# Turning the gathered rows of a feed forward on VectorE in 32 by 32 blocks instead of on TensorE

## The chip, the cores and the metric

The kernel runs on one core of one Trainium2 chip. The metric is the device time of one execution in microseconds (us). A core has TensorE (PE in the profile; PEld is its weight load), VectorE (DVE), ScalarE (ACT), GpSimd (POOL) and SyncE (SP). Each works through its own instructions in order and waits for the others on semaphores.

## The reference, cut to what matters

One layer of a graph network (8 heads of attention over 100,000 edges between 6250 nodes of 256 features) is followed by a feed forward with 8 experts. Only the second part is touched:

```python
x = x + _L0_gnn_ref(_layernorm(x), ...)          # graph attention
h = _layernorm(x)                                 # 6250 x 256
idx = argmax(softmax(h @ gate_w + gate_b))        # one expert for each row
C = ceil(1.25 * 6250 / 8)                         # 977 places in each expert
buf[idx, pos] = h                                 # 8 x 977 x 256, rows in order of arrival
hmid = relu(buf @ w1 + b1)                        # 256 -> 1024
ybuf = hmid @ w2 + b2                             # 1024 -> 256
x = x + nan_to_num(ybuf[idx, pos] * prob)
```

Everything is float32.

## The kernel before

The graph attention, the gate and the places of the rows come first. The feed forward (from line 1554) starts some 1291 us into the execution and is the last stage.

The 977 places of an expert are worked in two chunks, of 512 and of 465 rows, so there are 16 chunks (`NI`). A chunk is 4 tiles (`MT`) of 128 rows. For chunk t:

- GpSimd gathers its rows from HBM by indirect DMA into `xe` (`fetch`, up to three chunks ahead), and later writes the finished rows into the output by indirect DMA (`scatter`).
- ScalarE normalizes them into `xnb`, 4 instructions of 128 by 256 (`norm`, line 1684). After two tiles and after four it counts `k_x` up.
- The rows must become columns, since TensorE sums over the partition axis. TensorE turns 8 blocks of 128 by 128 into two PSUM banks (`turn`, line 1649), VectorE copies each bank into `xT` (`copy_xt`, line 1717, two copies of 128 by 512 in a chunk) and counts `m_xt` up.
- TensorE multiplies by w1 (`up`, line 1659): 8 groups of 128 hidden features, in 4 PSUM banks in turn. ScalarE adds the bias and clips each group into `h1` (`relu`, line 1698).
- TensorE multiplies by w2 (`down`, line 1670), tile by tile, into two PSUM banks in turn; tile m starts only when VectorE has read tile m-2 of the chunk (`m_yo`). It begins when all 8 groups of `relu` are done (`m_relu`).
- VectorE finishes each tile with 8 instructions in a chain (`finish` and `weigh_y`, lines 1730 to 1755): bias, weight, replacement of values that are not numbers, residual.

`xnb`, `xT`, `h1` and `yo` have two buffers each.

The order on each engine is written out by hand with a helper `slots`, which runs a list of (lag, function) in every slot s, for chunk s - lag: 4 slots straight, then a loop over bodies of 4 slots, then the rest straight.

```python
slots(pe, NI, 4, [(1, up), (0, turn), (1, down)])
slots(act, NI, 4, [(1, relu(range(RF))), (0, norm), (1, relu(range(RF, FC)))])
slots(dve, NI, 4, [(0, copy_xt), (1, finish)])
```

So TensorE turns chunk s between `up` and `down` of chunk s-1; ScalarE normalizes chunk s between the fifth and the sixth `relu` of chunk s-1; VectorE copies chunk s and then finishes chunk s-1. For the first chunk nothing stands between `norm`, `turn`, `copy_xt` and `up`.

Of the kernel before, what the change touches and what calls it, by code (L numbers as in the profile page):

```python
# [17 lines left out]
P = 128  # L18
# [26 lines left out]
def wait_for(eng, sem, count):  # L45

    if isinstance(count, int) and count <= 0:
        return
    eng.wait_ge(sem, count)
# [41 lines left out]
def build(nc, x, ed, srcw, dstp, W, att_s, att_d, bias, ln_s, ln_b, gate_w, gate_b, w1, b1, w2, b2, out):  # L91
# [26 lines left out]
    KD = D // P  # L118
# [13 lines left out]
    with ExitStack() as ctx:  # L132
# [6 lines left out]
        bank = [ctx.enter_context(nc.psum_tensor(f"bank{i}", [P, 512], F32)) for i in range(8)]  # L139
# [12 lines left out]
        ident = sb("ident", [P, P])  # L152
# [939 lines left out]
        MT = CH // P  # L1092
# [5 lines left out]
        xnb = [acc[:, oe + i * MT * D:oe + (i + 1) * MT * D].rearrange("p (m d) -> p m d", m=MT) for i in range(2)]  # L1098
# [8 lines left out]
        with ExitStack() as c3:  # L1107
# [38 lines left out]
            o = 3 * 512  # L1146
# [13 lines left out]
            o = 2048 + 2 * D  # L1160
# [393 lines left out]
        with ExitStack() as c4:  # L1554
            def sem4(name):
                return ctx.enter_context(nc.semaphore(name))

            NI = 2 * NX
            used = [CH, CAP - CH]
            last_m = used[1] - (MT - 1) * P  # L1560
            assert 0 < last_m <= P
# [20 lines left out]
            s_oc = sem4("s_oc")  # L1582
            k_x = sem4("k_x")
            s_out = [sem4(f"s_out{i}") for i in range(4)]
            m_t, m_th, m_xt, m_h, m_relu, m_y, m_yo, m_z = (sem4("m_" + n) for n in "t th xt h relu y yo z".split())
            k_w, k_b, k_n, k_c, k_p, k_q, k_o = (sem4("k_" + n) for n in "w b n c p q o".split())
            block = c4.enter_context(nc.Block())

# [50 lines left out]

            @block.tensor  # L1640
            def _(pe):
                def turn(t, r, n):
                    for half in range(2):
                        pe.wait_ge(k_x, 2 * t + half + 1)
                        wait_for(pe, m_xt, 2 * t + half - 1)
                        for m in range(MT // 2):
                            for k in range(KD):
                                c = half * (MT // 2) + m
                                mm = pe.transpose(bank[half][:, k * 256 + m * P:k * 256 + (m + 1) * P],  # L1649
                                                  xnb[r % 2][:, c, k * P:(k + 1) * P], ident[:, :])  # L1650
                        mm.then_inc(m_t if half == 1 else m_th, 1)

                def up(t, r, n):
                    pe.wait_ge(m_xt, 2 * t + 2)
                    pe.wait_ge(s_wt[r // 2], 32 * (n + 1))
                    for c in range(FC):
                        wait_for(pe, m_relu, FC * t + c - 3)
                        for k in range(KD):
                            mm = pe.matmul(bank[2 + c % 4][:, 0:used[r % 2]], w1s[r // 2][:, k, c * P:(c + 1) * P],  # L1659
                                           xT[r % 2][:, k, 0:used[r % 2]],  # L1660
                                           start=(k == 0), stop=(k == KD - 1))
                        mm.then_inc(m_h, 1)

                def down(t, r, n):
                    pe.wait_ge(m_relu, FC * (t + 1))
                    for m in range(MT):
                        wait_for(pe, m_yo, MT * t + m - 1)
                        pm = rows(r, m)
                        for c in range(FC):
                            mm = pe.matmul(bank[6 + m % 2][0:pm, 0:D], h1[r % 2][:, c, m * P:m * P + pm], w2s[r // 2][:, c, :],  # L1670
                                           start=(c == 0), stop=(c == FC - 1))
                        mm.then_inc(m_y, 1)

                slots(pe, NI, 4, [(1, up), (0, turn), (1, down)])

            @block.scalar
            def _(act):
                def norm(t, r, n):
                    wait_for(act, m_t, t - 1)
                    for m in range(MT):  # L1680
                        if m % (MT // 2) == 0:
                            arrived(act, t, r, n, m)
                            own(act, gate_act)
                        o = act.activation(xnb[r % 2][:, m, :], xe[r][:, m, 0:D], ACT.Identity, scale=xe[r][:, m, D:D + 1],  # L1684
                                           bias=xe[r][:, m, D + 1:D + 2])
                        if m % (MT // 2) == MT // 2 - 1:
                            o.then_inc(k_x, 1)

                def relu(cs):
                    def f(t, r, n):  # L1690
                        wait_for(act, m_y, MT * (t - 1))
                        if isinstance(t, int) and t == 0:
                            act.wait_ge(s_b, 16)
                        for c in cs:
                            act.wait_ge(m_h, FC * t + c + 1)
                            e = 2 * n + r // 2
                            own(act, gate_act)
                            act.activation(h1[r % 2][:, c, 0:used[r % 2]], bank[2 + c % 4][:, 0:used[r % 2]], ACT.Relu,  # L1698
                                           bias=b1s[:, bass.ds(e * FC + c, 1)]).then_inc(m_relu, 1)
                    return f  # L1700

                RF = FC // 2 + 1
                slots(act, NI, 4, [(1, relu(range(RF))), (0, norm), (1, relu(range(RF, FC)))])

            @block.vector
            def _(dve):
                dve.memset(zero, 0.0).then_inc(m_z, 1)
                dve.wait_ge(m_z, 1)

                def copy_xt(t, r, n):  # L1710
                    wait_for(dve, m_h, FC * (t - 1))
                    for half in range(2):
                        if half == 0:
                            dve.wait_ge(m_th, t + 1)
                        else:
                            dve.wait_ge(m_t, t + 1)
                        dve.tensor_copy(xT[r % 2][:, :, half * 256:(half + 1) * 256],  # L1717
                                        bank[half][:, :].rearrange("p (k n) -> p k n", k=KD)).then_inc(m_xt, 1)

                def finish(t, r, n):  # L1720
                    e = 2 * n + r // 2
                    wait_for(dve, s_out[(r - 2) % 4], 16 * MT * (n + (r - 2) // 4 + 1))
                    arrived(dve, t, r, n, MT - 1)
                    if isinstance(t, int) and t == 0:
                        arrived(dve, t, r, n, 0)
                        dve.wait_ge(s_b2, 16)
                    for m in range(MT):
                        dve.wait_ge(m_y, MT * t + m + 1)
                        pm = rows(r, m)
                        dve.tensor_tensor(yo[r % 2][0:pm, m, :], bank[6 + m % 2][0:pm, 0:D], b2s[0:pm, bass.ds(e * D, D)],  # L1730
                                          ALU.add).then_inc(m_yo, 1)
                        weigh_y(t, r, n, m)


                def weigh_y(t, r, n, m):
                    pm = rows(r, m)
                    y, i = yo[r % 2][0:pm, m, :], m % 2
                    done = MT * t + m
                    dve.wait_ge(m_yo, done + 1)
                    dve.tensor_tensor(y, y, xe[r][0:pm, m, D + 2:D + 3].to_broadcast([pm, D]), ALU.mult).then_inc(k_w, 1)  # L1740
                    dve.wait_ge(k_w, done + 1)
                    wait_for(dve, k_q, done - 1)
                    dve.tensor_scalar(bad[0:pm, i], y, 0.0, 0.0, ALU.mult, ALU.not_equal).then_inc(k_b, 1)  # L1743
                    dve.tensor_tensor(nan[0:pm, i], y, y, ALU.not_equal).then_inc(k_n, 1)
                    dve.tensor_scalar(yc[0:pm, i], y, 10000.0, -10000.0, ALU.min, ALU.max).then_inc(k_c, 1)  # L1745
                    dve.wait_ge(k_c, done + 1)
                    dve.wait_ge(k_n, done + 1)
                    dve.wait_ge(k_b, done + 1)
                    own(dve, gate_dve)
                    dve.copy_predicated(y, bad[0:pm, i], yc[0:pm, i]).then_inc(k_p, 1)  # L1750
                    dve.wait_ge(k_p, done + 1)
                    own(dve, gate_dve)
                    dve.copy_predicated(y, nan[0:pm, i], zero[0:pm, 0]).then_inc(k_q, 1)  # L1753
                    dve.wait_ge(k_q, done + 1)
                    dve.tensor_tensor(y, y, xe[r][0:pm, m, 0:D], ALU.add).then_inc(k_o, 1)  # L1755

                slots(dve, NI, 4, [(0, copy_xt), (1, finish)])


# [28 lines left out]
```

## Time and profile before

| what | value |
|---|---|
| median of 3 runs | 1764.86 us (1756.38 to 1765.22) |
| the profiled execution, its own time | 1760.07 us |
| its span in the trace | 1758.3 us |
| TensorE busy in the span | 1411.7 us (80%) |
| VectorE busy | 1260.5 us (72%) |
| ScalarE busy | 972.4 us (55%) |
| mean granted TensorE clock, as a share of full speed | 0.918 |

The span runs from the first to the last record of the trace; 1.8 us of the execution's own time lie outside it. Times in the trace are counted from the start of the span. A busy share is that of the whole span; each stage has its own limit. TensorE's matmuls are pipelined and their ends are modelled, so starts are safer to read than ends.

### The profile page before, as it was taken

The numbers are of one execution on the slowest core, as the hardware profiler recorded it, in microseconds if no ns is written. First come the engines' busy times: TensorE is split into PE (matmuls) and PEld (weight loads), VectorE is DVE, ScalarE is ACT, GpSimd is POOL, SyncE is SP. The second block draws the span as 40 slices with busy tenths as digits, with TensorE's granted clock in tenths as the row PEclk, the third lists the DMA queues.
The fourth block names the chain that finished last, engine by engine and source line by source line (L and its number), as shares of the span: only waits on it lengthen the run. The fifth ranks groups of instructions, "written<-read, shape, count | busy, mean of one in ns | idle before, by whom it ended". The sixth has DMA issues, their size and how long they took to land. (4 is left out here: it accounts for less than half of the span.)

```text
span 1758.3 us, 43179 instructions
## 1 busy us (share of the span) xinstructions
PE 1411.7 (80%) x11466; PEld 1034.7 (59%) x11466; DVE 1260.5 (72%) x4200; ACT 972.4 (55%) x2704; POOL 932.3 (53%) x994
## 2 busy tenths in 40 slices
PE   5805887878777877778787887798469999999997
PEld 4604665666666666566665666634246767676665
DVE  6526988888889887888888887889925445453544
ACT  3537777767777776777676776538422231313221
POOL 0157777777777777777777777070024232323201
PEclk9957999989989898998999998999779999999999
DMA  6444444444444444444444444072356132213300
GB/s 193 135 113 112 111 107 108 108 108 110 108 109 108 108 110 108 109 110 108 108 110 107 109 110 105 6 239 74 76 147 197 33 83 78 78 45 73 80 0 7
DMA packets 134255, 177.87 MB, mean 101 GB/s; under 512 B 59653, under 2 KB 103408, under 8 KB 133996
## 3 DMA queue, kind: packets, MB, share of 16 engines
q0 software_dynamic: 44352, 120.54, 26.6%
q1 hardware_dynamic: 89196, 55.68, 11.1%
q14 instruction: 109, 0.89, 0.2%
q10 hardware_dynamic: 576, 0.39, 0.1%
q8 instruction: 22, 0.36, 0.1%
HBM read 156.46 MB, written 29.27 MB: 106 GB/s over the span
## 5 line engine op out<-in xcount | busy, mean ns | idle before, releaser
L174 POOL DMA_INDIRECT G<-table,srcs x784 | 756.4, 965 | 259.8 <-issue 192.6
L835 PE MATMUL bank<-x_sb,oh 128*128 128x264 f32 x1968 | 556.8, 432 | 15.5 <-DVE x_sb L1051 14.2
L835 PEld LDWEIGHTS bank<-x_sb,oh 128*128 128x128 f32 x1968 | 394.5, 211 | 105.5 <-issue 32.8
L1051 DVE TENSOR_TENSOR x_sb<-G,bank 128x1024 f32<-128x1024 f32 x246 | 291.9, 1214 | 8.2 <-ACT bank L714 4.5
L1698 ACT ACTIVATE G<-bank,b1s 128x465 f32<-128x465 f32 (+1 forms) x128 | 85.1, 666 | 327.1 <-PE bank L1659 327.1
L746 ACT ACTIVATE dist<-iota_n,drel 128x128 bf16<-128x128 f32 x820 | 248.9, 397 | 0.0
L1627 POOL DMA_INDIRECT out<-ohT,tabs x64 | 67.1, 1049 | 285.6 <-DVE ohT L1755 276.4
L793 PE MATMUL bank<-ident,scm 128*96 128x128 f32 x82 | 26.1, 318 | 155.1 <-ACT scm L708 143.1
L1074 DVE TENSOR_TENSOR acc<-acc,bank 128x264 f32 x246 | 104.9, 426 | 50.8 <-PE bank L835 33.2
L1717 DVE COPY oh<-bank 128x512 f32<-128x512 f32 x32 | 20.7, 686 | 158.0 <-PE bank L1649 158.0
L730 ACT COPY ohT<-bank 128x768 bf16<-128x768 bf16 x164 | 122.8, 802 | 0.9 <-PE bank L804 0.9
L761 ACT CAST oh<-ohT 128x1536 f32<-128x1536 bf16 x82 | 119.4, 1456 | 0.0
L1670 PE MATMUL bank<-acc,G 128*128 128x256 f32 (+1 forms) x512 | 112.6, 381 | 1.6 <-ACT G L1698 0.8
L1670 PE MATMUL bank<-w2f,G 128*128 128x256 f32 (+1 forms) x512 | 112.6, 381 | 0.6
L1659 PE MATMUL bank<-oh,w1f 128*128 128x512 f32 (+1 forms) x256 | 108.2, 581 | 0.8 <-DVE oh L1717 0.8
L793 PEld LDWEIGHTS bank<-ident,scm 128*96 128x96 f32 x82 | 11.0, 134 | 163.0 <-issue 162.4
L1659 PE MATMUL bank<-oh,acc 128*128 128x512 f32 (+1 forms) x256 | 106.2, 573 | 0.0
L755 ACT ACTIVATE ohT<-dist 128x1280 bf16<-128x1280 bf16 x82 | 104.1, 1270 | 2.6
L1670 PEld LDWEIGHTS bank<-acc,G 128*128 128x128 f32 (+1 forms) x512 | 94.1, 185 | 19.1 <-issue 2.2
L1670 PEld LDWEIGHTS bank<-w2f,G 128*128 128x128 f32 (+1 forms) x512 | 94.1, 185 | 17.5 <-issue 2.0
L708 ACT COPY scm<-G 128x32 f32 x246 | 44.3, 243 | 106.5 <-SPq L54 105.0
L784 PEld LDWEIGHTS bank<-dmb,ohT 128*128 128x128 bf16 x2952 | 82.4, 96 | 29.4 <-DVE dmb L975 13.7
(267 smaller groups left out, 2382.3 us busy)
## 6 DMA issues: line engine op xcount, KB each, us to landing
G<-table,srcs POOLq DMA_INDIRECT x784
acc<-in_L_ffn_w SPq DMA_DIRECT2D x8, 1024.0 KB, 7.5
table<-hrow SPq DMA_DIRECT2D x49, 132.0 KB, 1.8
out<-rows_d SPq DMA_DIRECT2D x1, 6250.0 KB
rows_d<-acc SPq DMA_DIRECT2D x6, 1024.0 KB, 4.8
G<-in_x SPq DMA_DIRECT2D x3, 1664.0 KB, 17.5
w1f<-in_L_ffn_w SPq DMA_DIRECT2D x4, 1024.0 KB, 5.3
w2f<-in_L_ffn_w SPq DMA_DIRECT2D x4, 1024.0 KB, 8.1
```

What stands on the lines that cost most here:

```text
L174: pool.indirect_dma_start(Gf2[:, o:o + ROW], None, table, bass.IndirectOffsetOnAxis(srcs[:, w * SUB + j:w * SUB + j + 1], 0)).then_inc(s_g ...
L730: act.copy(ohTb[:, r % 2, half * NH:(half + 1) * NH, :].rearrange("p j e -> p (j e)"), bOHb[half]).then_inc(a_oh, 1)
L746: o = act.activation(dist[:, i, :], iota_n[:, :], ACT.Abs, scale=-1.0, bias=drel[:, r % 2, NJ - NA + i:NJ - NA + i + 1])
L755: act.activation(ohb[:, r % 2, NJ - NA:NJ, :], dist[:, :, :], ACT.Relu, scale=-1.0, bias=1.0).then_inc(a_one, 1)
L761: act.copy(oh[:, r % 2], ohb[:, r % 2]).then_inc(a_f32, 1)
L784: mm = pe.matmul(bDE[:, j * 16:j * 16 + 16], ohTb[:, r % 2, j, :], dmb[:, r % 2, i, j // SUB, :], start=(i == 0), stop=(i == 2))
L835: mm = pe.matmul(bAG[(r + u) % 2][:, 0:ROW], oh[:, r % 2, j, :], W[:, j * ROW:(j + 1) * ROW], start=(s == 0), stop=(s == SUB - 1))
L1051: dve.tensor_tensor(W4[:, u * SUB:(u + 1) * SUB].rearrange("p s h g -> p (s h) g")[:, :, 0:HC], g, e.unsqueeze(2).to_broadcast([P, SUB * H ...
L1074: dve.tensor_tensor(a, a, bAG[(r + u) % 2][:, 0:ROW], ALU.add).then_inc(d_acc, 1)
L1659: mm = pe.matmul(bank[2 + c % 4][:, 0:used[r % 2]], w1s[r // 2][:, k, c * P:(c + 1) * P], xT[r % 2][:, k, 0:used[r % 2]], start=(k == 0), ...
L1670: mm = pe.matmul(bank[6 + m % 2][0:pm, 0:D], h1[r % 2][:, c, m * P:m * P + pm], w2s[r // 2][:, c, :], start=(c == 0), stop=(c == FC - 1))
L1698: act.activation(h1[r % 2][:, c, 0:used[r % 2]], bank[2 + c % 4][:, 0:used[r % 2]], ACT.Relu, bias=b1s[:, bass.ds(e * FC + c, 1)]).then_in ...
```

## The change

`turn` on TensorE and `copy_xt` on VectorE go. VectorE turns the rows itself: `turn_x` waits until all four tiles of the chunk are normalized and then issues 32 transposes (4 groups of source partitions, 4 groups of target partitions, 2 halves of the features). One transpose takes 32 partitions and, from each of the 4 tiles, 32 columns, and writes 4 turned blocks of 32 by 32 straight into `xT`. `m_xt` now counts 4 in a chunk, one after each 8 transposes. `up` moves from lag 1 to lag 0 and `down` too, since no turn stands between them any more. `norm` now waits for the transposes of the chunk two before, which read its buffer. The semaphores `m_t` and `m_th` are gone.

```diff
+            SQ = 32
+            QB = P // SQ
...
-                def turn(t, r, n):
-                    for half in range(2):
-                        pe.wait_ge(k_x, 2 * t + half + 1)
-                        wait_for(pe, m_xt, 2 * t + half - 1)
-                        for m in range(MT // 2):
-                            for k in range(KD):
-                                c = half * (MT // 2) + m
-                                mm = pe.transpose(bank[half][:, k * 256 + m * P:k * 256 + (m + 1) * P],
-                                                  xnb[r % 2][:, c, k * P:(k + 1) * P], ident[:, :])
-                        mm.then_inc(m_t if half == 1 else m_th, 1)
-
                 def up(t, r, n):
-                    pe.wait_ge(m_xt, 2 * t + 2)
+                    pe.wait_ge(m_xt, QB * (t + 1))
...
-                slots(pe, NI, 4, [(1, up), (0, turn), (1, down)])
+                slots(pe, NI, 4, [(0, up), (0, down)])
...
                 def norm(t, r, n):
-                    wait_for(act, m_t, t - 1)
+                    wait_for(act, m_xt, QB * (t - 1))
...
-                def copy_xt(t, r, n):
+                def turn_x(t, r, n):
                     wait_for(dve, m_h, FC * (t - 1))
-                    for half in range(2):
-                        if half == 0:
-                            dve.wait_ge(m_th, t + 1)
-                        else:
-                            dve.wait_ge(m_t, t + 1)
-                        dve.tensor_copy(xT[r % 2][:, :, half * 256:(half + 1) * 256],
-                                        bank[half][:, :].rearrange("p (k n) -> p k n", k=KD)).then_inc(m_xt, 1)
+                    dve.wait_ge(k_x, 2 * t + 2)
+                    for q in range(QB):
+                        for c in range(QB):
+                            for k in range(KD):
+                                o = dve.transpose(xT[r % 2][c * SQ:(c + 1) * SQ, k, :].rearrange("p (m n) -> p m n", n=P)[:, :, q * SQ:(q + 1) * SQ],
+                                                  xnb[r % 2][q * SQ:(q + 1) * SQ, :, k * P + c * SQ:k * P + (c + 1) * SQ])
+                        o.then_inc(m_xt, 1)
...
-                slots(dve, NI, 4, [(0, copy_xt), (1, finish)])
+                slots(dve, NI, 4, [(0, turn_x), (1, finish)])
```

## Rows read from the trace of the kernel before

**Rows 1.** The page, part 2: busy tenths in 40 equal slices of the span.

```profile
PE   5805887878777877778787887798469999999997
DVE  6526988888889887888888887889925445453544
```

**Rows 2.** Windows at the stage's start and of one later slot.

```profile
core 0: us, PE busy (x) PEld busy (x) DVE busy (x) ACT busy (x) POOL busy (x), PEclk, DMA share, GB/s
1283.00:1295.50 12.50, 2.10 (x9) 1.43 (x9) 2.52 (x4) 2.08 (x4) 6.93 (x7) 0.61 0.39 123
...
1621.30:1650.10 28.80, 28.65 (x105) 18.44 (x105) 13.01 (x35) 7.34 (x12) 8.42 (x8) 1.00 0.44 108
```

**Rows 3.** Chain that ended last, merged: start us, length us, what; from 1283 us.

```profile
1292.62 2.11 PE bank L1649 x8
...
1294.75 0.70 DVE oh L1717
...
1295.50 15.95 PE bank L1659 x32
...
1410.00 13.75 PE bank L1659 x32
...
1423.93 0.70 ACT G L1698
...
1424.75 14.08 PE bank L1670 x64
```

**Rows 4.** Groups of instructions by line and shape: count, busy us, mean ns, idle before.

```profile
L1649 PE MATMUL bank<-ident,acc 128*128 128x128 f32 x128 | 17.6, 283 | 10.3 <-ACT acc L1684 10.3
...
L908 DVE TENSOR_SCALAR ohT<-iota_n,drel 128x128 bf16<-128x128 f32 x164 | 40.9, 306 | 6.6 <-PE bank L820 2.1 <-issue 1.9 <-ACT oh L761 0.2
```

**Rows 5.** Timeline (start us, length us, engine, line) of a 465-row slot and after.

```profile
1607.63 12.64 PE L1659 MATMUL bank<-oh,acc 128*128 128x465 f32 x32
...
1611.03 0.43 DVE L1755 TENSOR_TENSOR ohT<-ohT,acc 128x256 f32<-128x256 f32 x1
...
1616.35 2.06 ACT L1684 ACTIVATE acc<-acc 128x256 f32<-128x256 f32 x4
...
1620.12 1.04 PE L1649 MATMUL bank<-ident,acc 128*128 128x128 f32 x8
...
1620.48 0.65 ACT L1698 ACTIVATE G<-bank,b1s 128x465 f32<-128x465 f32 x1 [0.91 <-PE bank L1659]
...
1621.27 14.07 PE L1670 MATMUL bank<-acc,G 128*128 128x256 f32 x64
...
1625.26 0.42 DVE L1730 TENSOR_TENSOR ohT<-bank,x_sb 128x256 f32<-128x256 f32 x1 [3.22 <-PE bank L1670]
...
1626.26 0.29 DVE L1743 TENSOR_SCALAR x_sb<-ohT 128x256 int32<-128x256 f32 x1
1626.47 0.42 DVE L1744 TENSOR_TENSOR x_sb<-ohT 128x256 int32<-128x256 f32 x1
...
1631.68 0.42 DVE L1755 TENSOR_TENSOR ohT<-ohT,acc 128x256 f32<-128x256 f32 x1
1632.03 0.42 DVE L1730 TENSOR_TENSOR ohT<-bank,x_sb 128x256 f32<-128x256 f32 x1
...
1635.18 13.90 PE L1659 MATMUL bank<-oh,w1f 128*128 128x512 f32 x32
...
1644.71 2.06 ACT L1684 ACTIVATE acc<-acc 128x256 f32<-128x256 f32 x4
```

**Rows 6.** Timeline of the last slot, in which no chunk is left to turn.

```profile
1720.31 12.64 PE L1659 MATMUL bank<-oh,acc 128*128 128x465 f32 x32
...
1733.07 0.65 ACT L1698 ACTIVATE G<-bank,b1s 128x465 f32<-128x465 f32 x1 [0.91 <-PE bank L1659]
1733.78 14.08 PE L1670 MATMUL bank<-acc,G 128*128 128x256 f32 x64 [0.83 <-ACT G L1698]
```

**Rows 7.** Timeline at the stage's start: the first chunk's normalization.

```profile
1291.47 2.08 ACT L1684 ACTIVATE acc<-acc 128x256 f32<-128x256 f32 x4 [15.41 <-PEq L1107]
```

More of the change, by code:

```diff
@@ L1584, in build @@
             s_out = [sem4(f"s_out{i}") for i in range(4)]
-            m_t, m_th, m_xt, m_h, m_relu, m_y, m_yo, m_z = (sem4("m_" + n) for n in "t th xt h relu y yo z".split())
+            m_xt, m_h, m_relu, m_y, m_yo, m_z = (sem4("m_" + n) for n in "xt h relu y yo z".split())
             k_w, k_b, k_n, k_c, k_p, k_q, k_o = (sem4("k_" + n) for n in "w b n c p q o".split())
```

## The prediction

> **What bounds the kernel now.** I read the page's slices first, then the windows of the feed forward, the chain of waits through it, the groups by line, and last the timeline of single slots. The slices show where the change can act: in the last quarter of the span TensorE stands at 9 tenths while VectorE falls to 4 or 5 [rows 1]. The window of a slot says it more sharply: 28.65 of 28.80 us busy on TensorE, at the full clock, and 13.01 on VectorE [rows 2]. So the stage looks bound by TensorE, with more than half of VectorE free, and whatever leaves TensorE looks like a gain. The groups by line seem to price it: the turns are busy for 17.6 us in all [rows 4].
>
> That reading is too quick. The chain shows why: after an `up` of 512 rows it doesn't pass through the turns; it runs from `up` over ScalarE's last `relu` (0.70 us) into `down` [rows 3]. `down` needs all eight groups of `relu`, and the last one can only begin when `up` has ended. The turns stand in that gap. The slot of 465 rows shows the race: turns from 1620.12 for 1.04 us, to 1621.16; last `relu` from 1620.48 for 0.65 us, to 1621.13; `down` at 1621.27 [rows 5]. The busy microsecond of turning fills a hole that is there anyway.
>
> **What leaves TensorE.** The last slot has no chunk to turn, and so is the experiment already made. From the start of `up` to that of `down` it takes 1733.78 - 1720.31 = 13.47 us [rows 6]; the same slot with turns takes 1621.27 - 1607.63 = 13.64 [rows 5]. Without turns, a 465-row slot saves 0.17 us. For a 512-row slot there is no such pair; the chain gives 0.12 us between the end of the last `relu` (1424.63) and `down` (1424.75), against 0.06 without turns (1733.72 to 1733.78) [rows 3, 6], so about 0.06. Turns of chunks 1 to 15 lie in such gaps: 15 times between 0.06 and 0.17 us, 0.9 to 2.6 us. I take 0.1 each, 1.5 us.
>
> **What comes to VectorE.** 32 transposes of 32 partitions by 128 columns replace two copies of 0.69 us. The trace has no such instruction. Its cost is bounded by pace, from start to start where nothing is waited for. A 256-column instruction with one source follows the next at 1626.47 - 1626.26 = 0.21 us; one with two sources takes 1632.03 - 1631.68 = 0.35 us [rows 5]. 128 columns can hardly go faster than 0.21; and the 128-column instruction that is nearest in shape lasts 0.306 us on average [rows 4], which is the price if one transpose doesn't overlap the next. I take 0.225, near the lower end, because independent instructions on VectorE do overlap in these rows (0.42 long, 0.35 apart). A chunk's turn is then 32 x 0.225 = 7.2 us (6.7 to 9.8).
>
> **Is it hidden?** In the 465-row slot VectorE has finished the chunk before at 1611.46, `norm` of the next chunk ends at 1618.41, and the first tile of `down` calls VectorE at 1625.26 [rows 5]. Between the last two lie 6.85 us, or 0.214 for each transpose. Beyond that `finish`, which is queued behind the transposes, starts late. That alone costs nothing: `down` waits for it only at its third tile, at 1621.27 + 2 x 14.07 / 4 = 1628.31, and needs then only that the first tile's 0.42 us read is over. So the transposes may last until about 1627.8, 9.4 us, 0.293 each. A 512-row slot has about 0.3 us more (`norm` ends 11.6 us after `up` starts there, `down` follows at 14.75 to 14.9) [rows 3, 5]. At 7.2 us `finish` comes 0.4 us late, its tiles at 3.4 us each then run no slower than TensorE's at 3.52, and it ends some 4 us into the next `up`, long before the next `norm` is done. Next in line are GpSimd's scatters, 0.4 us later and with slack. Nothing in the middle of the stage gets longer. The cover is gone above 0.293 us: then each excess counts 32 x 15 times.
>
> **Where it isn't hidden.** For the first chunk nothing runs beside the turn. Before: `norm` from 1291.47, its first half turned while the second is normalized, the last copy from 1294.75, `up` at 1295.50 [rows 3, 7]. After: the transposes wait for all four tiles, at 1291.47 + 2.08 = 1293.55; with 0.05 us for the semaphore on each side and 7.2 us they let `up` begin at 1300.85, 5.4 us later (4.9 at a pace of 0.21, 8.0 at 0.306). Everything behind it moves by that. VectorE's 0.9 us of zeroing just before is over by then.
>
> The clock at that point: the granted share was 0.61 ahead of the first `up` [rows 2], and this one took 15.95 us against 13.75 later [rows 3], so 2.2 us went to the lower of the two levels, although turns had run from 1292.62. If those turns brought the rise forward, by at most the 2.9 us from their start to that of `up`, their loss costs half of that, 1.45 us; I take nothing and keep 1.45 for the range. The Trainium skill ("TensorE: Matmul & The Clock Gate", Part 4) says that transposes don't count as TensorE's work for the clock in the way matmuls do. By that rule the term is nothing; the low share ahead of the first `up` agrees, without proving it.
>
> **The sum.** +5.4 at the start, -1.5 in the slots: +3.9 us. On the profiled execution's own time, 1760.07 us (span 1758.3 and 1.8 around it), that is 1764.0. This execution stands 4.8 us under the median of the runs, 1764.86; on the median it is 1768.8. I say 1768, 0.2% over the median and less than a measurement of this kernel can tell from no change (0.5%, 8.8 us: its three runs already spread that far).
>
> **The rivals.**
>
> *VectorE becomes the bound (slower).* Place: `finish` behind 32 transposes; it decides above 0.293 us each. If they follow each other at the whole duration of a 128-column instruction, 0.306, a turn is 9.8 us: +8.0 at the start, 15 x 0.4 = 6 in the slots, -1.5: +12.5 us, 1777. If 4-byte blocks are streamed twice, so that the pace is that of 256 columns, 0.35, a turn is 11.2 us: +9.4, 15 x 1.8 = 27: some +35 us, 1800. For it: no transpose stands in the trace, and four runs of 32 columns are no plain stream. Against it: half of VectorE's time is free and the pace rows sit well under the limit. I give 0.12 to the first form and 0.10 to the second. The Trainium skill ("VectorE: DVE Perf Modes", The three transpose paths, and the rules for kernel authors behind it) speaks against this change: it wants a 128 by 128 turn on TensorE where PSUM will do, and lists 311 ns for VectorE's blocks over 128 columns, in bf16. Taken as a pace, its figure gives, as an estimate, 9.95 us in a chunk and some +15 us in all. No row here shows it.
>
> *TensorE's time is what counts (faster).* If `down` really waited for the turns, each would give back its 1.1 us of busy time (17.6 / 16): -17.6 + 5.4 = -12 us, 1753. For it: TensorE's 28.65 of 28.80 us. Against it: the slot without turns, which is only 0.17 us shorter. 0.05.
>
> *The start is covered.* If a later stage of the start-up (the gathers that wait for the output's copy, the second expert's weights) took up the 5.4 us, the slots' gain alone would be left, -1.5 us, 1763. Against it: the chain runs through the first `up` without a wait. 0.05.
>
> **How the numbers follow.** The forecast has 0.68. Its own range is +2.3 (pace 0.21, 2.6 back from the slots) to about +8.5 (pace up to 0.27 with the clock term), 1767 to 1773 on the median, and the runs' spread widens it downwards, to about 1758. The range adds the first form of the slower rival and its clock term, up to 1784, and starts at 1757; it leaves out the double streaming and most of the faster case. Faster by over 0.5%: 0.05. Within 0.5%: forecast and covered start, less the few cases in which the forecast's upper end and the run's noise add up: 0.71. Slower: 0.24.
>
> **What the profile after would show.** Transposes of one line on VectorE, 512 of them, about 0.225 us apart, from just after each `norm`; the first `up` 5.4 us later relative to the first `norm`; slots with `up` to `down` of 13.47 us (465 rows), TensorE idle for about 0.9 us before `down`, waiting for ScalarE; no wait of `up` for the transposes except the first; `finish` starting up to half a microsecond late. Wrong would be: gaps inside `down` ahead of its third tile that end with VectorE's read, a pace over 0.29, or a slot shorter by nearly 1 us.

## The result and the profile after

Over 20 runs of each kernel the changed one takes 1766.70 us (1761.84 to 1772.22) and the one before 1760.69 us (1755.25 to 1765.55): ratio 1.0034, 95% interval 1.0025 to 1.0044, some 6 us slower. Against the predicted 1768 us, and a change of +3.9, the mechanism held and two terms of the sum were off.

The page's slices (part 2) answer to [rows 1]: TensorE as full as before in the last quarter, VectorE up from 3 to 5 tenths to 6 or 7 in all but the last slice. The group of the new instruction follows (columns as in [rows 4]).

```profile
PE   5806878778787877778787877798359999999997
DVE  6426988888889887998888986899846767676764
...
L1707 DVE STREAM_TRANSPOSE oh<-acc 32x128 f32<-32x128 f32 x512 | 127.0, 281 | 107.2 <-ACT acc L1675 103.1
```

The timeline of the changed kernel at the start of the stage answers to [rows 3, 7]: norm, the 32 transposes, the first `up` (line 1650).

```profile
1288.06 2.07 ACT L1675 ACTIVATE acc<-acc 128x256 f32<-128x256 f32 x4 [15.47 <-PEq L1107]
...
1290.24 8.20 DVE L1707 STREAM_TRANSPOSE oh<-acc 32x128 f32<-32x128 f32 x32 [1.09 <-ACT acc L1675]
...
1298.49 16.11 PE L1650 MATMUL bank<-oh,w1f 128*128 128x512 f32 x32 [19.63 <-DVE oh L1707]
```

From norm to `up` it takes 1298.49 - 1288.06 = 10.43 us; before it was 1295.50 - 1291.47 = 4.03. That is 6.40 us more, and TensorE waits for all of it.

The timeline of a 465-row slot answers to [rows 5].

```profile
1610.72 12.64 PE L1650 MATMUL bank<-oh,acc 128*128 128x465 f32 x32
...
1619.44 2.06 ACT L1675 ACTIVATE acc<-acc 128x256 f32<-128x256 f32 x4
...
1621.53 8.19 DVE L1707 STREAM_TRANSPOSE oh<-acc 32x128 f32<-32x128 f32 x32 [6.25 <-ACT acc L1675]
1623.57 0.65 ACT L1689 ACTIVATE G<-bank,b1s 128x465 f32<-128x465 f32 x1 [0.91 <-PE bank L1650]
1624.35 14.07 PE L1661 MATMUL bank<-acc,G 128*128 128x256 f32 x64 [0.99 <-ACT G L1689]
1629.76 0.42 DVE L1721 TENSOR_TENSOR ohT<-bank,x_sb 128x256 f32<-128x256 f32 x1
```

From `up` to `down` (line 1661): 1624.35 - 1610.72 = 13.63 us, against 13.64 with turns in between. TensorE now stands idle for 0.99 us where it turned before. `finish` (line 1721) begins 5.41 us after `down`, where it was 3.99, so 1.4 us late, and `down` runs through.

The whole stage splits into three parts. Everything ahead of it is the same code, yet it begins anywhere from 1288.1 to 1294.8 us in the traces below; so the traces are compared by the stage, and whole times by the timed runs alone.

| trace | first norm to first up | first up to last down | last down to end | stage |
|---|---|---|---|---|
| before | 4.03 | 438.28 | 24.52 | 466.83 |
| after | 10.43 | 438.46 | 24.85 | 473.74 |
| first_on_pe | 4.10 | 438.01 | 24.95 | 467.06 |
| lag_one | 10.44 | 438.32 | 24.53 | 473.29 |
| four_more | 10.43 | 440.25 | 24.52 | 475.20 |
| twelve_more | 10.44 | 476.61 | 24.57 | 511.62 |
| before_fine | 4.03 | 432.37 | 24.43 | 460.83 |
| after_fine | 10.43 | 421.07 | 24.46 | 455.96 |
| fine_first_pe | 4.10 | 421.63 | 24.76 | 450.49 |
| wide | 9.47 | 439.39 | 24.58 | 473.44 |
| by_target | 10.43 | 438.21 | 24.60 | 473.24 |
| best_narrow | 4.10 | 421.63 | 24.81 | 450.54 |
| best_wide | 4.10 | 419.35 | 24.44 | 447.89 |
| four_forms | 10.44 | 476.73 | 24.54 | 511.71 |

After against before: 6.40 at the start, 0.18 in the slots, 0.33 at the end, 6.9 us in all. The end varies by more than that from trace to trace (24.43 to 24.95).

### The profile page after: what moved, and what is told of

It is laid out like the page before. It is cut to its first block and busy times, and to the rows that moved or that the text cites. A ratio compares the mean times of both kernels' runs of the same rounds, so it can differ in the third digit from the quotient of the medians.

```text
span 1761.8 us, 43361 instructions
## 1 busy us (share of the span) xinstructions
PE 1391.1 (79%) x11338; PEld 1014.7 (58%) x11338; DVE 1366.5 (78%) x4680; ACT 972.7 (55%) x2704; POOL 933.0 (53%) x994
## 3 DMA queue, kind: packets, MB, share of 16 engines
q1 hardware_dynamic: 89196, 55.68, 10.9%
## 5 line engine op out<-in xcount | busy, mean ns | idle before, releaser
L835 PE MATMUL bank<-x_sb,oh 128*128 128x264 f32 x1968 | 550.2, 428 | 16.0 <-DVE x_sb L1051 13.9
L1707 DVE STREAM_TRANSPOSE oh<-acc 32x128 f32<-32x128 f32 x512 | 127.0, 281 | 107.2 <-ACT acc L1675 103.1
```

The lines of the kernel that those rows point to most:

```text
L835: mm = pe.matmul(bAG[(r + u) % 2][:, 0:ROW], oh[:, r % 2, j, :], W[:, j * ROW:(j + 1) * ROW], start=(s == 0), stop=(s == SUB - 1))
L1707: o = dve.transpose(xT[r % 2][c * SQ:(c + 1) * SQ, k, :].rearrange("p (m n) -> p m n", n=P)[:, :, q * SQ:(q + 1) * SQ], xnb[r % 2][q * SQ: ...
```

## The experiments

**Is the uncovered first turn the whole loss?** Chunk 0 is turned on TensorE as before, the other 15 on VectorE.

```diff
                 def up(t, r, n):
+                    if isinstance(t, int) and t == 0:
+                        turn(t, r, n)
...
                 def turn_x(t, r, n):
+                    if isinstance(t, int) and t == 0:
+                        ...                      # the two copies of before, each counting m_xt by 2
+                        return
```

> Theory (the first chunk's turn, which nothing covers, is the whole loss): with chunk 0 turned on TensorE as before and chunks 1 to 15 on VectorE, the first up starts 4.0 us after the first norm again instead of 10.4, and the time is that of the kernel before: ratio 1.000, within 0.1%. Rival (every slot pays some 0.4 us, through VectorE's late finish or contention): the ratio stays at 1.003 or above.

The ratio is 1.0013 (1.0000 to 1.0026), 1763.25 against 1760.56 us. The timeline of its start:

```profile
1294.14 2.08 ACT L1687 ACTIVATE acc<-acc 128x256 f32<-128x256 f32 x4 [15.45 <-PEq L1107]
...
1297.49 0.69 DVE L1717 COPY oh<-bank 128x512 f32<-128x512 f32 x1 [0.27 <-PE bank L1650]
...
1298.24 15.66 PE L1662 MATMUL bank<-oh,w1f 128*128 128x512 f32 x32 [0.85 <-DVE oh L1717]
```

4.10 us from norm to `up`, and a stage of 467.06 us against 466.83: the loss is gone with the first turn, and 15 chunks turned on VectorE cost nothing in the stage. The rival is out: the slots together take 438.01 us against 438.28, and the ratio lies wholly under 1.003. The ratio itself is a little over the 1.001 that was expected at most, and its interval just reaches 1.000; of its 0.13% the stage shows 0.2 us, and where the rest would lie, if there is one, isn't settled.

**Where the short last slot came from.** The order of TensorE's work is unchanged; the last chunk moves out of the loop.

```diff
-                slots(pe, NI, 4, [(0, up), (0, down)])
+                slots(pe, NI, 4, [(1, up), (1, down)])
```

> Only the lags on TensorE go from 0 to 1, which leaves its order of work as it is but moves the last chunk out of the loop. Theory A (the short last slot of the kernel before, 13.47 us from up to down, came from absent turns): nothing changes, the last slot stays as long as the other 465-row slots. Theory B (it came from lying outside the loop, where waits are against constants): the last slot falls from 13.63 to 13.47 us, the 465-row slots in the loop stay at 13.63; the time falls by under 0.2 us, which one look can't tell.

The last slots in the timelines of TensorE, first the changed kernel:

```profile
1723.40 12.64 PE L1650 MATMUL bank<-oh,acc 128*128 128x465 f32 x32
1736.95 14.08 PE L1661 MATMUL bank<-acc,G 128*128 128x256 f32 x64 [0.91 <-ACT G L1689]
```

and then with lags of 1:

```profile
1729.30 12.64 PE L1650 MATMUL bank<-oh,acc 128*128 128x465 f32 x32
1742.77 14.08 PE L1661 MATMUL bank<-acc,G 128*128 128x256 f32 x64 [0.83 <-ACT G L1689]
```

13.55 us becomes 13.47, what the last slot of the kernel before took [rows 6]. Well inside the loop the 465-row slots alternate between 13.55 and 13.63 in both kernels, with turns and without. Theory B holds, except that the last slot started from 13.55, not 13.63. The trace of the kernel before had shown it already: its first 465-row slot also lies outside the loop, and takes 1339.70 - 1326.23 = 13.47 us with a turn in it.

```profile
1326.23 12.64 PE L1659 MATMUL bank<-oh,w1f 128*128 128x465 f32 x32
1338.71 1.04 PE L1649 MATMUL bank<-ident,acc 128*128 128x128 f32 x8
1339.70 14.08 PE L1670 MATMUL bank<-w2f,G 128*128 128x256 f32 x64
```

ScalarE has a loop of its own, and it seems to count too: the second 465-row slot of the changed kernel, outside TensorE's loop but inside ScalarE's, takes 13.55 us, and 13.63 with lags of 1, inside both. The one run with lags of 1 took 1769.04 us, from a stage that began 5.9 us later than in the trace of after; the stage itself is 0.5 us shorter.

**How far the cover reaches.** Some transposes more in each chunk but the first, from the same rows into an unused part of the buffer; nothing reads them. 4 here, 12 in the second kernel.

```diff
+                    for i in range(0 if isinstance(t, int) and t == 0 else 4):
+                        spare = oh[:, r % 2].rearrange("p a b -> p (a b)")[:, KD * CH + i // QB * P:KD * CH + (i // QB + 1) * P]
+                        dve.transpose(spare[i % QB * SQ:(i % QB + 1) * SQ, :].rearrange("p (m n) -> p m n", n=SQ),
+                                      xnb[r % 2][0:SQ, :, 0:SQ])
                     for q in range(QB):
```

> 4 more transposes in each chunk but the first (36 of them, results into an unused buffer). By the cover worked out (36 x 0.257 = 9.24 us against 9.34 in a 465-row slot): slots as long as with 32, no gap inside down; the time within noise of the changed kernel. Rival (each transpose added costs): 15 x 4 x 0.257 = 15 us more.

> 12 more transposes in each chunk but the first (44). By the cover: 11.3 us, 1.95 over the limit in each of 7 slots of 465 rows and 1.5 in each of 8 of 512 rows: 25 us more than the changed kernel, as gaps ahead of down's third tile that end with VectorE's read of the first. Rival (each transpose added costs): 15 x 12 x 0.257 = 46 us; rival (VectorE is covered anyway): 0.

The stage is 1.5 us longer with 4 (one run: 1770.25 us), where nothing had been expected, and 37.9 us longer with 12 (one run: 1806.91), where 25 had been. The timeline of a 512-row slot with 12:

```profile
1624.73 3.78 DVE L1706 STREAM_TRANSPOSE oh<-acc 32x128 f32<-32x128 f32 x12 [5.61 <-ACT acc L1675]
...
1628.02 7.17 PE L1661 MATMUL bank<-acc,G 128*128 128x256 f32 x32 [1.03 <-ACT G L1689]
1628.52 8.20 DVE L1711 STREAM_TRANSPOSE oh<-acc 32x128 f32<-32x128 f32 x32
1636.75 0.42 DVE L1725 TENSOR_TENSOR ohT<-bank,x_sb 128x256 f32<-128x256 f32 x1
...
1637.22 7.17 PE L1661 MATMUL bank<-acc,G 128*128 128x256 f32 x32 [2.04 <-DVE ohT L1725]
```

`down` stops after two tiles (32 records of 64), and goes on when VectorE has read the first: the gap stands where the working put it. The gap was expected too small because the added transposes take longer: 1628.52 - 1624.73 = 3.79 us for 12, 0.316 each instead of 0.257. With that the turn is 3.79 + 8.20 = 11.99 us. The wait in the slots of 465 rows is 2.8 us and so the cover there 9.2; with 4 more the turn is 9.46 and the wait about 0.25. Both give 9.2 us, where 9.4 had been worked out for the prediction. Up to the cover an added transpose costs nothing, above it its full length.

**What a turn on TensorE is worth without the gap.** In its first tile `down` waits for `relu` group by group instead of for all eight ahead, first in the kernel before, then in the changed one.

```diff
                 def down(t, r, n):
-                    pe.wait_ge(m_relu, FC * (t + 1))
                     for m in range(MT):
                         ...
                         for c in range(FC):
+                            if m == 0:
+                                pe.wait_ge(m_relu, FC * t + c + 1)
```

> The kernel before, but down waits for relu group by group in its first tile instead of for all eight ahead. Theory (the turns fill the gap that relu's tail leaves): the gap closes, but the turns stand in its place; only the last slot, which has no turn, loses its 0.7 us; 1 to 3 us less in all, ratio 0.998 to 1.000. Rival (the gap is something else): 16 us less, 0.991, as in the changed kernel with the same edit; or nothing.

> The changed kernel with the same edit of down. Theory: without turns the whole gap between up and down closes, 0.99 us in 16 slots: 15.8 us less than the changed kernel, so 6 - 15.8 = -10 us against the kernel before, ratio 0.994. Rival (VectorE's transposes become the bound when the slot is 1 us shorter; the cover falls from 9.3 to about 8.4 us, against 8.2 needed): gaps inside down, and less than half of that gain.

The kernel before gains 0.32% (ratio 0.9968, 0.9954 to 0.9982), the changed one comes to 0.9936 (0.9915 to 0.9957) of the kernel before. A 512-row slot of the first in the timeline, from `turn` on:

```profile
1592.51 1.04 PE L1649 MATMUL bank<-ident,acc 128*128 128x128 f32 x8
1592.88 0.69 ACT L1699 ACTIVATE G<-bank,b1s 128x512 f32<-128x512 f32 x1 [1.02 <-PE bank L1659]
1593.39 13.98 PE L1671 MATMUL bank<-acc,G 128*128 128x256 f32 x64
```

and of the second a 465-row slot:

```profile
1602.48 12.64 PE L1650 MATMUL bank<-oh,acc 128*128 128x465 f32 x32
...
1614.96 14.22 PE L1662 MATMUL bank<-acc,G 128*128 128x256 f32 x64
1615.33 0.65 ACT L1690 ACTIVATE G<-bank,b1s 128x465 f32<-128x465 f32 x1 [0.91 <-PE bank L1650]
```

`down` now starts before the last `relu` has ended. From `up` to `down` the slots take 13.35 and 14.61 us with turns, 12.48 and 13.73 without: here, and only here, a chunk's turn costs its 0.87 us. 15 of them are 13 us. What the kernel before won, 5.9 us in the slots where 1 to 3 us in all had been expected, is 0.99 in the last slot, 0.1 in each `down`, and the 0.12 to 0.3 by which a `down` behind all eight came later than its turns alone explain. In the changed kernel the slots win 17.4 us, where 15.8 had been expected. The shortened cover showed as well: behind 465-row slots `down` takes about 14.0 us where 13.81 is its length, as waits for VectorE's first read.

**Both together.** The edit of `down` and chunk 0 on TensorE.

> The changed kernel with the edit of down, and chunk 0 turned on TensorE. Theory: both effects add, 6 - 15.8 - 6.4 = -16 us against the kernel before, ratio 0.991.

The ratio is 0.9909 (0.9884 to 0.9934), 1746.82 against 1760.58 us, and the stage 450.49 us, 16.3 less than before. The two effects add but for about 1 us: alone, the edit of `down` took 10.9 us off the stage of the kernel before, and the turn of chunk 0 took 6.7 off that of the changed one.

**What a transpose costs.** One instruction for both halves of the features, 16 in a chunk, 256 columns each.

```diff
-                            for k in range(KD):
-                                o = dve.transpose(xT[...][c * SQ:(c + 1) * SQ, k, :]..., xnb[...])
+                            o = dve.transpose(xT[r % 2][c * SQ:(c + 1) * SQ, :, :].rearrange("p k (m n) -> p m k n", n=P)[:, :, :, q * SQ:(q + 1) * SQ],
+                                              xnb[r % 2][q * SQ:(q + 1) * SQ, :, :].rearrange("p m (k n) -> p m k n", n=P)[:, :, :, c * SQ:(c + 1) * SQ])
```

> The changed kernel with 16 transposes of 32 partitions by 256 columns in a chunk (both halves of the features in one) instead of 32 by 128. If a transpose has a fixed part of about 0.12 us and 1.04 ns for each column: 0.39 us each, 6.2 us in a chunk instead of 8.2, the first up 2.0 us earlier, ratio to the kernel before 1.002. If each block of 32 by 32 has its own price (0.064 us): 0.51 us each, no change, 1.003.

The 16 take 7.24 us, 0.45 each: between the two expectations. The first `up` starts 0.96 us earlier, but took 17.03 us to the 16.11 of after: the granted clock is 0.50 there in the third 2 us of `up`, where in after it is 0.93. Why it rose later isn't shown. The ratio is 1.0031 (1.0016 to 1.0045). Three prices now asked for one reason: 0.257 on average, 0.316 for the added ones, 0.45 for twice the columns. The timeline of single transposes in the kernel with 12 more, the last added one and then the chunk's own, shows where the average comes from:

```profile
1628.20 0.30 DVE L1706 STREAM_TRANSPOSE oh<-acc 32x128 f32<-32x128 f32 x1
1628.52 0.30 DVE L1711 STREAM_TRANSPOSE oh<-acc 32x128 f32<-32x128 f32 x1
1628.75 0.26 DVE L1711 STREAM_TRANSPOSE oh<-acc 32x128 f32<-32x128 f32 x1
1629.02 0.30 DVE L1711 STREAM_TRANSPOSE oh<-acc 32x128 f32<-32x128 f32 x1
```

The two halves of the features make a pair, from the same group of source partitions to the same group of target partitions. The second of a pair starts 0.23 us after the first, 0.07 before that has ended, and is shorter (0.26 us); the next pair, with another target group, starts 0.27 us later, just after the end of the one before. The added ones change their target group each time, and each starts 0.02 us after the end of the one before. A new order of the loops was to tell whether the change of the target group of partitions is the difference.

```diff
-                    for q in range(QB):
-                        for c in range(QB):
+                    for c in range(QB):
+                        for q in range(QB):
```

> The changed kernel with its 32 transposes in another order: the group of target partitions changes 4 times in a chunk instead of 16 times (the group of source partitions 16 times instead of 4). Theory (a change of the target group costs some 0.12 us; fits 0.257 us a transpose on average with a change at every second, 0.316 for the added ones with a change at each, 0.45 for those of 256 columns with a change at each): 32 x 0.197 + 4 x 0.12 = 6.8 us in a chunk instead of 8.2, the first up 1.4 us earlier, ratio to the kernel before 1.0026. Rival (the added ones were slow for another reason, such as their target in one run; a block of 32 by 32 costs what it costs): 8.2 us, 1.0034.

The chunk takes 8.20 us as before, the stage 473.24, the ratio is 1.0046 (1.0029 to 1.0063). The theory falls: 4 changes of the target group in place of 16 save nothing.

Then 12 transposes were added in four forms: the target in one run of 128 columns or in four runs of 32, crossed with the same source block each time or another.

> 12 more transposes in each chunk but the first, in four forms by the chunk's number modulo 4: target in one run of 128 or in four runs of 32, crossed with the same source block again or another source at each. Theory (a target in one run costs 0.06 us more): 0.316 us each where the target is one run, 0.257 where it is four. Rival (reading the same source again): 0.316 with the same source, 0.257 with others. Rival (a target group that changes at every instruction, 0.12 us for a change, already spoken against by the run ordered by target): 0.316 in all four. In each case the chunk's waits follow from the length of its turn over 9.2 us.

```diff
+                        if r == 0:
+                            dve.transpose(one, same)
+                        elif r == 1:
+                            dve.transpose(four, same)
+                        elif r == 2:
+                            dve.transpose(one, turns)
+                        else:
+                            dve.transpose(four, turns)
```

All four take 3.79 us for 12. The groups by line:

```profile
L1716 DVE STREAM_TRANSPOSE oh<-acc 32x128 f32<-32x128 f32 x48 | 14.5, 302 | 31.1 <-ACT acc L1675 30.5
L1720 DVE STREAM_TRANSPOSE oh<-acc 32x128 f32<-32x128 f32 x48 | 14.5, 302 | 22.7 <-ACT acc L1675 22.1
L1718 DVE STREAM_TRANSPOSE oh<-acc 32x128 f32<-32x128 f32 x48 | 14.5, 302 | 18.1 <-ACT acc L1675 17.5
L1714 DVE STREAM_TRANSPOSE oh<-acc 32x128 f32<-32x128 f32 x36 | 10.9, 302 | 14.8 <-ACT acc L1675 14.3
```

So neither the target's form nor the repeated source makes the difference; the rival of a change at every instruction is left, which the order by target had spoken against only for the target group taken alone. What fits every trace is that a transpose overlaps the one before it only if both have the same group of source and the same group of target partitions. In both loop orders that is so within each pair and nowhere else (starts 0.24 and 0.27 to 0.30 us apart in the traces of after and by_target); among the added ones and the wide ones it never is (0.316 and 0.45). A pair takes 0.50 us, two of the added ones 0.63. That was put together after the runs: no run changed the groups and nothing else, so it stays open as a rule.

**The version that beats both.** The edit of `down`, chunk 0 on TensorE, the order by target, and in the second kernel the wide transposes too.

> The edit of down, chunk 0 on TensorE, and the order of by_target. By the theory the turn falls under the shortened cover (8.2 us), the waits of 0.14 to 0.24 us inside down of the 465-row slots go: some 2 us less than without the order, ratio to the kernel before 0.990. By its rival: 0.991, as without the order.

> As best_narrow, with 16 transposes of 256 columns in a chunk, ordered by target. By the theory 16 x 0.33 + 4 x 0.12 = 5.8 us in a chunk; all of it covered, so no faster than best_narrow: 0.990.

The first gives 0.9900 (0.9880 to 0.9920), the second 0.9891 (0.9870 to 0.9912), 1740.33 against 1759.30 us; these intervals don't tell the two apart. By their stages, the first is no better than without the new order (450.54 and 450.49 us), as its turn still takes 8.20 us. The wide one takes 7.24 (5.8 had been expected), falls under the shortened cover, and every `down` is back at 13.81 or 13.82 us: 447.89, which the narrow one's theory had credited to the order.

## Why the prediction was right, and where its sum was off

*TensorE's turns lie in a gap.* Right, and shown from both sides: slots as long as before without turns, 0.87 us each once the gap is closed. The rival that counts TensorE's time would have been right in a kernel whose `down` doesn't wait for all of `relu`.

*What leaves TensorE, -1.5 us.* This term failed: it measured 0 (438.28 and 438.46 us). The step was "the last slot ... is the experiment already made". The last slot lacks turns, but it also lies outside the loop, and the run with lags of 1 shows that the second is the cause. The 13.64 us beside it was a slot inside the loop; the first 465-row slot, outside it and with turns, takes 13.47 as well. The reading of 0.12 against 0.06 us between `relu` and `down` had the same flaw. With lag 0 the last chunk moved into the loop and lost 0.08 us; the 465-row slots came to 13.55 and 13.63 us, not 13.47.

*The uncovered first turn, +5.4 us.* Right in kind, and shown by putting that turn alone back; it measured 6.40. The term was mis-sized by the pace: 0.257 us on average in place of 0.225, inside the bounds of 0.21 and 0.306 (8.20 us in a chunk, 7.2 taken).

*Hidden in the other 15 chunks.* Right: the turn takes 8.2 us, the cover measured 9.2 us against 9.4 worked out. At 8.2 us `finish` starts 1.4 us late, not 0.4, and `down` still runs through. The margin was 1.0 us, not 2.2: the slower rival was nearer than its chance of 0.22 suggests. At 0.29 us a transpose it would have begun.

*The clock at the start, nothing taken.* From the first `up` to the first `down` it takes 16.52 and 16.81 us in the two traces with turns ahead of it and the old wait, and 16.72 to 16.98 in six without, 17.89 in a seventh (wide). So the loss of the turns costs 0.2 us or so there, less than these traces scatter; the bound of 1.45 wasn't needed. The granted clock agrees. The windows of the second and third 2 us of the first `up` (columns as in [rows 2]), first in the kernel before, then in the changed one:

```profile
1297.50:1299.50 2.00, 2.00 (x4) 0.88 (x3) 0.00 (x0) 0.11 (x1) 1.70 (x2) 0.51 1.06 178
1299.50:1301.50 2.00, 2.00 (x6) 0.85 (x5) 0.00 (x0) 0.81 (x2) 1.39 (x3) 1.00 1.04 120
...
1300.49:1302.49 2.00, 2.00 (x4) 0.88 (x3) 0.00 (x0) 0.10 (x1) 0.00 (x0) 0.50 0.78 247
1302.49:1304.49 2.00, 2.00 (x5) 0.76 (x4) 0.00 (x0) 0.64 (x2) 0.00 (x0) 0.93 0.65 241
```

In both the clock rises about 4 us into `up`, with turns ahead of it or without.

*The sum.* Both errors went the same way and made it 2 to 3 us too small: +3.9 against 6.0 in the timed runs and 6.9 in the traces. That the predicted 1768 us is so close to 1766.7 owes something to the median of the first three runs, which lay 4 us above that of twenty.

## What to carry to other kernels

Work that an engine does while it would wait anyway is worth nothing when it is removed: look at what ends the wait behind it, not at its busy time, and remove the wait first. A step moved to a second engine is free where that engine idles, but the first pass of a pipeline has no neighbour to hide behind; leave that pass where it was shortest. A slot that looks like a free experiment in the trace may differ in more than one thing, such as lying outside a loop.

## What the runs showed of the hardware

A transpose of 32 partitions by 128 float32 columns on VectorE starts 0.23 to 0.24 us after one with the same groups of source and target partitions, before that one has ended. Behind one with another group it starts only when that has ended: 0.27 us after one of 0.26, 0.316 after one of 0.30. One of 256 columns behind another group starts every 0.45 us. The form of the target (one run or four) makes no difference (3.79 us for 12 either way). Eight turns of 128 by 128 float32 blocks on TensorE cost the path 0.87 us at the full clock. Slots of 465 rows with the same work take 0.08 to 0.16 us longer inside the loops than outside them (13.55 and 13.63 against 13.47 us).
